# Two reorderings at the openings of a four-stage transformer kernel: value projections before the queries, router links between the projections

## The chip, the cores and the metric

The kernel runs on one core of one Trainium2 chip. The metric is the device time of one execution in microseconds (us). Five engines work side by side, each through its own instructions in order, and wait for one another on semaphores: TensorE (PE; its weight loads are shown as PEld), VectorE (DVE), ScalarE (ACT), GpSimd (POOL) and SyncE (SP, here only a queue that issues transfers).

## The reference, cut to what matters

Four layers run over 4 sequences of 512 tokens with 256 features, in float32: attention (32 query heads, 8 key/value heads of 64), a mixture of experts (8 experts of 176, the best 2 of 8, and a shared feed forward of 352), a latent attention (16 heads), a feed forward of 1024. Each has a layer norm ahead and one behind.

```python
q = (hidden_states @ q_w.T).reshape(b, s, NH, HD).transpose(0, 2, 1, 3)
k_r = hidden_states @ kr_w.T
...
c_kv = hidden_states @ down_w.T
k_c = c_kv @ upk_w.T
v = (c_kv @ upv_w.T).reshape(b, s, NKV, HD).transpose(0, 2, 1, 3)
...
shared = jax.nn.silu(x @ Ws_gate) * (x @ Ws_up) @ Ws_down
scores = jax.nn.softmax(x @ W_router, axis=-1)
topk_vals, topk_idx = jax.lax.top_k(scores, TOP_K)
onehot = jax.nn.one_hot(topk_idx, E, dtype=x.dtype)
combine = jnp.einsum('bsk,bske->bse', topk_vals, onehot)
```

## The kernel before, in words

Every layer is first laid out as a list of steps, in Python. Each engine then walks the same list and emits its own share of each step, so the list is the order on all five engines at once. A layer has a prologue (all that must stand before the first sequence's main loop), then the sequences one after another. The change touches two prologues only.

**Precision.** A float32 operand is split into a rounded high part (written by ACT) and a low part (DVE subtracts), and a product is three matmuls: high with high, low with high, high with low. So each matrix product is 6 matmuls of 512 columns here (two halves of the 256 features), and what leaves a PSUM bank for another product needs ACT first and then DVE.

**The first attention's prologue** (`attention_steps`, `early_prepared` and `late`). Steps that use a PSUM bank take the four `misc` banks in turn; step n waits until step n - 4 has given its bank back (`misc_free`). In order: `xT` (2 steps: normed tokens transposed), `key` 0 to 3 (one per 128 tokens: 6 matmuls on PE, then the rotation of positions: three multiplications on DVE, an addition on POOL), `keyT` 0 to 2 and `hold` (keys transposed, 4 transposes each; `keyT` is evicted by four ACT copies of 64x512 and two DVE subtractions, `hold` by one DVE copy into `wq_raw`), `query` 0 to 3 (as `key`), `queryT` 0 to 3, two `even` steps, `top` and `topT` for the first two groups of queries (row maxima, written to `mcol` by DVE and to `mrow` by DVE, an SP transfer of 4 KB and a POOL copy), `value` 0 to 3 (6 matmuls each, an ACT copy to `Vh`, a DVE subtraction to `Vl`), `keysplit` (four ACT copies and two DVE subtractions that finish the last key pair, out of `wq_raw`). Then the main loop begins: `unit` i (scores on PE, two exponentials on ACT, a subtraction on POOL) and `pv` (scores times values). Unit 2 is the first to need the second `topT`'s row of maxima (`m_moved`), and the score bank of unit 0. A `top` of one head is read by a DVE custom instruction (L1702).

**The feed forward's prologue** (`feed_forward_steps`, `build`). Weights come as 14 hidden tiles through a stage of three slots (SP loads a slot, ACT writes the high part, DVE the low part: step `weights`). The first three tiles are the shared expert's; tile 3 is the first routed one. `project` t is 12 matmuls on PE (gate and up) and a Silu on ACT, `product` t is on DVE, `high` and `low` t split the product, `down` t is 6 matmuls, two tiles behind. `router`, `routerT`, `logits`, `share`, `rank` work out the experts' weights for 512 tokens (small DVE links, one exponential), `combine` transposes the result on PE and DVE copies it to `cT`; `even` keeps the bank count even. Then SP's queue takes over: `store_weights(0)` waits for `combine`'s copy, writes 16 KB to DRAM, waits for that, and `spread_row` reads each expert's row back into 128 partitions (`f_rows`), five transfers for the first three routed tiles:

```python
if t == 6:
    store_weights(0)
for j in range(ROUTED):
    if j // 3 == t - 6:
        spread_row(0, j)
```

`product` 3 multiplies by such a row, and waits until all five have landed (`row_landed`). On DVE `low` 2 and `c_scale` (four multiplications) stand behind it. `c_scale` feeds `c_oproj`, 16 matmuls of the attention layer's last output projection, which stand on PE behind `down` 2.

Of the kernel before, what the change touches and what calls it, by code (L numbers as in the profile page):

```python
# [33 lines left out]
TT = SEQ // P  # L34
# [5 lines left out]
NH0, NKV0, HD0 = 32, 8, 64  # L40
# [218 lines left out]
def feed_forward_steps(nt, moe):  # L259

    counts = {}

    def build(tiles, begin_at, end_at, first=False):
        steps, items = [], 0

        def add(kind, *args, ring=False):
            nonlocal items
            steps.append((kind, args, items if ring else None))  # L290
            items += ring

        def carried_out(name):
            if name == "c_oproj":
                for k in range(KD):
                    add("c_oproj", k, ring=True)
            elif name == "c_yT":
                for c in range(2):
                    add("c_yT", c, ring=True)
                add("c_center")  # L300
            else:
                add(name)

        def opening(name):
            if name == "xT":
                for k in range(KD):
                    add("xT", k, ring=True)
            elif name in ("routerT", "logits", "combine", "even"):
                add(name, ring=True)
            else:  # L310
                add(name)

        def leaving(name):
            if name == "yT":
                for c in range(2):
                    add("yT", c, ring=True)
            else:
                add(name)

        def beside(t, slot):  # L320
            for name, place in PLACES[moe].items():
                if name in ("yT", "y_center", "residual"):
                    if end_at is not None and place == (t - end_at + 2, slot):
                        leaving(name)
                elif name.startswith("c_"):
                    if first and place == (t, slot):
                        carried_out(name)
                elif begin_at is not None and place == (t - begin_at, slot):
                    opening(name)

        def down(t):
            add("down", t)
            if t == nt - 1:
                add("leave")

        if tiles[0] == 0:
            opening("xT")
            add("weights", 0)
            add("c_recip")
            if moe:  # L340
                add("router")
                add("weights", 1)
                add("project", 0)
                opening("routerT")
                add("project", 1)
                opening("logits")
                opening("share")
            else:
                add("weights", 1)
        for t in tiles:  # L350
            beside(t, 0)
            if t >= 2:
                add("low", t - 2)
            beside(t, 1)
            if not (moe and tiles[0] == 0 and t < 2):
                add("project", t)
            if first and t + 2 < nt:
                add("weights", t + 2)
            beside(t, 2)
            beside(t, 3)  # L360
            add("product", t)
            if moe and tiles[0] == 0 and t == 0:
                opening("rank")
                opening("combine")
                opening("even")
            beside(t, 4)
            if moe and tiles[-1] == nt - 1 and t in (8, 9):
                add("next_center" if t == 8 else "next_norm")
            if t >= 1:
                add("high", t - 1)  # L370
            beside(t, 5)
            if t >= 2:
                down(t - 2)
            beside(t, 6)
        if tiles[-1] == nt - 1:
            add("low", nt - 2)
            add("high", nt - 1)
            down(nt - 2)
            add("low", nt - 1)
            down(nt - 1)  # L380
            if moe:
                for c in range(2):
                    add("y_kept", c, ring=True)
            else:
                leaving("yT")
                leaving("y_center")
                leaving("residual")
        counts[len(counts)] = items
        return steps

    prologue = build(range(AHEAD), None, nt + 2, first=True)
    opening = build(range(AHEAD, nt + AHEAD), AHEAD, nt + 2, first=True)
    body = build(range(AHEAD, nt + AHEAD), AHEAD, nt + 2)
    final = build(range(AHEAD, nt), None, nt + 2)
    if counts[0] % 2:
        raise ValueError("the prologue needs an even number of items")
    assert counts[1] % 2 == 0 and counts[2] % 2 == 0
    return prologue, opening, body, final, counts[0], counts[1] - counts[2], counts[2]
# [617 lines left out]
def attention_steps(latent, rslots, prep):  # L1016
# [29 lines left out]
    def add(kind, *args, ring=None):  # L1046
        n = None
        if ring:
            n = count[ring]
            count[ring] += 1  # L1050
        steps.append((kind, args, n))
        count["high"] += kind in HIGH
        count["topT"] += kind == "topT"

    def rope(kind, *args):

        n = count["m"]
        count["m"] += 1
        steps.append((kind, (*args, count["rope"]), n))
        count["rope"] += 1  # L1060

    def query_weights(p):
        return [] if latent else [lambda: add("wquery", p, ring="wquery")]

    def query(p):
        return [lambda c=c: rope("query", p, c) for c in range(TT * (2 if latent else 1))]

    def queryT(p):
        return [lambda i=i: add("queryT", p, i, ring="m") for i in range(HPAIR if latent else HPAIR // 2)]

    def tops(p, q):
        n = P * (q + 1)
        per = max(1, 512 // n)
        per = {1: 4, 2: 2, 3: 1, 4: 1}[q + 1]
        return [lambda h=h: add("top", p, q, tuple(range(h, h + per)), ring="m")
                for h in range(0, HPAIR, per)]

    def topT(p, q):
        return [lambda: add("topT", p, q, ring="m")]
# [11 lines left out]
    def run(fs):  # L1091
        for f in fs:
            f()
# [10 lines left out]
    def early_prepared():  # L1104

        center, norm = [lambda: add("center")], [lambda: add("norm")]
        xT = [lambda k=k: add("xT", k, ring="m") for k in range(KD)]
        keys = [lambda j=j: rope("key", j) for j in range(TT)]
        split = [lambda i=i: add("wsplit", i) for i in range(prep[0])]
        fold = [lambda i=i: add("fold", i) for i in range(prep[1])]  # L1110
        if not latent:
            return ([lambda: add("constants")] + center + split + fold[:2] + norm + fold[2:] + [lambda: add("tables")] +
                    xT + query_weights(0) + keys + [lambda h=h: add("keyT", h, ring="m") for h in range(NKV0 // 2 - 1)] +
                    [lambda: add("hold", NKV0 // 2 - 1, ring="m")] + query(0) + queryT(0))
        queries = query(0)
        return (center + split[:2] + fold[:2] + norm + xT + split[2:3] + fold[2:4] + keys + [lambda: add("cnorm")] +
                fold[4:] + split[3:] + queries[1::2][:2] + [lambda: add("hold", 0, ring="m")] + queries[1::2][2:] + queries[0::2] + queryT(0))

    def late():


        maxima = tops(0, 0) + topT(0, 0), tops(0, 1) + topT(0, 1)
        while count["m"] % 4:
            add("even", count["m"] % 4, ring="m")
        if latent:
            return [lambda: add("keysplit")] + maxima[0], maxima[1], [lambda: add("csplit")]
        values = [lambda j=j: add("value", j, ring="m") for j in range(TT)]
        return maxima[0], maxima[1], values + [lambda: add("keysplit")]

    run(early() if prep is None else early_prepared())  # L1130
    for part in late():
        run(part)
    assert count["m"] % 4 == 0
    prologue, before = steps, dict(count)
    units = [(p, q, g, k) for p in range(npair) for q in range(TT) for g in range(2) for k in range(q + 1)]
# [80 lines left out]
    opening = sequence(False, True)  # L1216
# [7 lines left out]
def attention(nc, tag, x, const, w, a):  # L1224
# [4 lines left out]
    latent = w["latent"]  # L1229
    prep = w.get("prep")  # L1230
    prologue, opening, body, final, before, later, count, NPAIR = attention_steps(latent, w["rslots"], prep and prep["counts"])
    NU, NG = count["unit"], count["evac"]
    none = dict.fromkeys(before, 0)
# [1054 lines left out]
```

## Time and profile before

| | us |
|---|---|
| median of 3 runs | 2021.38 |
| the three runs | 2013.08, 2024.52, 2021.38 |
| profiled execution, its own time | 2016.88 |
| its span, first to last instruction | 2015.1 |
| PE busy | 1819.1 (90%) |
| DVE, ACT, POOL busy | 1326.2, 1109.5, 897.8 |
| mean granted TensorE clock | 0.973 of full |

The first attention's prologue lies in the first 72 us of the span, the feed forward's prologue between 974 and some 1040 us. In between, and behind, PE is the busiest engine.

### The profile page before, as it was taken

How to read it: one execution, taken by the hardware profiler on the slowest of the kernel's cores; microseconds unless marked ns; L12 is line 12 of the kernel's file. 1: busy time of each engine (PE TensorE's matmuls, PEld its weight loads, DVE VectorE, ACT ScalarE, POOL GpSimd, SP SyncE). 2: the span in 40 equal slices, each digit the busy share in tenths (PEclk: the TensorE clock that was granted, in tenths of full speed). 3: DMA queues.
4: the chain of work that ended last, by engine and by line, in shares of the span. 5: the costliest groups of instructions: out<-in, count | busy, mean ns of one | idle time of the engine just before them, and what ended most of it. 6: DMA issues, size and time to landing. Idle time of an engine off the chain costs nothing. (4 is left out here: it accounts for less than half of the span.)

```text
span 2015.1 us, 28149 instructions
## 1 busy us (share of the span) xinstructions
PE 1819.1 (90%) x7937; PEld 1310.2 (65%) x7976; DVE 1326.2 (66%) x3072; ACT 1109.5 (55%) x2101; POOL 897.8 (45%) x754
## 2 busy tenths in 40 slices
PE   5888989899998899988799999899999899997997
PEld 3666656666665566665577877677667666764785
DVE  5667766877667776775476665658667566655665
ACT  2576766777676767767433232365465455564221
POOL 3476656776576665766100000256345345442000
PEclk8899999999999999999899999999999999998999
DMA  2001101111111001101421213000000000003000
GB/s 100 22 23 44 34 22 54 34 44 33 45 39 39 34 32 44 44 28 39 128 78 59 58 47 141 1 2 23 7 18 23 12 12 21 19 16 90 6 21 21
DMA packets 44605, 78.38 MB, mean 39 GB/s; under 512 B 14992, under 2 KB 17680, under 8 KB 43952
## 3 DMA queue, kind: packets, MB, share of 16 engines
q1 hardware_dynamic: 44464, 76.72, 12.1%
q8 instruction: 62, 1.02, 0.2%
q14 instruction: 79, 0.65, 0.1%
HBM read 73.34 MB, written 2.95 MB: 38 GB/s over the span
## 5 line engine op out<-in xcount | busy, mean ns | idle before, releaser
L1460 POOL TENSOR_TENSOR a_probs_l<-a_probs,a_probs_h 128x512 fp32r<-128x512 f32 x320 | 420.7, 1322 | 282.4 <-ACT a_probs L1531 164.1
L1460 POOL TENSOR_TENSOR lent_high<-a_probs,lent_high 128x512 fp32r<-128x512 f32 x160 | 207.9, 1299 | 255.5 <-ACT a_probs L1531 156.2
L1531 ACT ACTIVATE a_probs<-a_score 128x512 f32<-128x512 f32 x480 | 286.2, 596 | 26.9 <-POOL lent_high L1460 24.6
L1529 ACT ACTIVATE a_probs_h<-a_score 128x512 fp32r<-128x512 f32 x320 | 191.9, 600 | 170.6 <-PE a_score L1908 166.7
L577 ACT ACTIVATE f_sg<-f_gate 128x512 f32<-128x512 f32 x88 | 52.6, 598 | 260.9 <-PE f_gate L764 260.9
L1529 ACT ACTIVATE lent_high<-a_score 128x512 fp32r<-128x512 f32 x160 | 95.9, 600 | 153.2 <-PE a_score L1908 124.8
L1540 ACT ACTIVATE a_drow<-a_pv 1x512 f32<-1x512 f32 x192 | 113.0, 589 | 104.2 <-PE a_pv L1921 100.6
L1908 PE MATMUL a_score<-a_qa,a_keyh 128*128 128x512 f32 x320 | 135.7, 424 | 32.8 <-ACT a_probs L1531 26.2
L1877 PE MATMUL a_misc<-a_keyh,a_qa 128*128 128x512 f32 (+3 forms) x512 | 159.1, 397 | 6.5 <-DVE a_mcol L1702 4.6
L1702 DVE CUSTOM_DVE_ANT_0 a_misc<-a_misc,layer_mask_row 128x384 f32<-128x384 f32 (+1 forms) x256 | 153.9, 647 | 15.4 <-PE a_misc L1877 11.1
L1921 PE MATMUL a_pv<-a_probs_h,a_Vh 128*128 128x512 f32 x320 | 148.1, 463 | 9.2 <-POOL a_probs_l L1460 8.4
L1547 ACT ACTIVATE t_out<-a_pv 64x256 f32<-64x256 f32 x384 | 145.1, 378 | 7.0
L111 POOL TENSOR_TENSOR f_out_rstd<-f_out_var,all_minus_half 128x4 f32<-128x4 f32 x9 | 10.8, 1201 | 266.5 <-DVE f_out_var L106 266.5
L1908 PE MATMUL a_score<-a_mrow,a_keyl 65*128 65x512 f32 x320 | 127.9, 400 | 0.0
L1921 PE MATMUL a_pv<-a_probs_l,a_Vh 128*128 128x512 f32 x320 | 127.1, 397 | 0.0
L1921 PE MATMUL a_pv<-a_probs_h,a_Vl 128*128 128x512 f32 x320 | 127.0, 397 | 0.0
L1455 POOL TENSOR_TENSOR layer_rot<-layer_rot,a_crossed 128x512 f32<-128x512 f32 x80 | 104.5, 1316 | 46.0 <-DVE a_crossed L1658 40.6
L1921 PE MATMUL a_pv<-lent_high,a_Vh 128*128 128x512 f32 x320 | 119.3, 454 | 3.9 <-POOL lent_high L1460 3.8
L1877 PEld LDWEIGHTS a_misc<-a_keyh,a_qa 128*128 128x128 f32 x512 | 98.6, 204 | 31.8 <-DVE a_mcol L1702 14.3
L1932 PE MATMUL a_misc<-t_out,t_wo 128*128 128x512 f32 x240 | 111.6, 609 | 7.9 <-DVE t_out L1740 4.0
L1740 DVE TENSOR_TENSOR t_out<-t_out,a_rtile 128x512 f32<-128x512 f32 x60 | 96.0, 1600 | 34.4 <-DMA a_rtile<-a_recips 33.6
L1707 DVE TENSOR_REDUCE a_mcol<-a_misc 128x4 f32<-128x512 f32 (+1 forms) x144 | 93.5, 687 | 32.2 <-PE a_misc L1877 31.7
(252 smaller groups left out, 4640.0 us busy)
## 6 DMA issues: line engine op xcount, KB each, us to landing
a_rtile<-a_recips SPq DMA_DIRECT2D x120, 128.0 KB, 2.9
f_stage<-in_f_weights SPq DMA_DIRECT2D x22, 384.0 KB, 5.2
a_wq_raw<-in_a_query SPq DMA_DIRECT2D x16, 512.0 KB, 3.6
t_wo<-in_a_out SPq DMA_DIRECT2D x16, 512.0 KB, 3.6
t_wo<-a_recips SPq DMA_DIRECT2D x56, 128.0 KB, 2.9
f_rows<-f_weights_of_experts SPq DMA_DIRECT2D x16, 256.0 KB, 4.2
a_rowsums<-a_drow SPq DMA_DIRECT2D x192, 2.0 KB
t_out<-a_recips SPq DMA_DIRECT2D x4, 512.0 KB, 5.9
```

Of the source, the lines that this page charges most:

```text
L1455: nc.gpsimd.tensor_tensor(dst, dst, at(crossed, r % 2 * CW, (64, heads), (1, 64)), ALU.add).then_inc(rotated, 1)
L1460: nc.gpsimd.tensor_tensor(probs_l[:, i % 2, :], probs[:, i % WHOLE, :], probs_h[:, i % 3, :].bitcast(F32), ALU.subtract).then_inc(lows_rea ...
L1529: nc.scalar.activation(probs_h[:, i % 3, :], score[i % 2][:], ACT.Exp, scale=scale)
L1531: nc.scalar.activation(probs[:, i % WHOLE, :], score[i % 2][:], ACT.Exp, scale=scale).then_inc(probs_ready, 1)
L1540: nc.scalar.activation(drow[32 * slot:32 * slot + 1, :], bank[sums_at:sums_at + 1, :], ACT.Copy).then_inc(drow_done, 1)
L1547: ins = nc.scalar.activation(dst, v[:, odd::2, :], ACT.Copy)
L1702: nc.vector.tensor_tensor_reduce(bank, bank, w["mask_row"][:, 4 * P - n:4 * P], 1.0, MASKED, ALU.add, ALU.max, mcol[:, q, heads[0]:heads[0 ...
L1740: nc.vector.tensor_tensor(o, o, r, ALU.mult).then_inc(scaled, 1)
L1877: ins = nc.tensor.matmul(misc[i % 4][:, c * n:(c + 1) * n], qa[:, p % 2, h, q * P:(q + 1) * P], kh, start=not shared, stop=not shared or h ...
L1908: ins = nc.tensor.matmul(bank[:], st, mv, start=(t == 0), stop=(t == len(terms) - 1))
L1921: ins = nc.tensor.matmul(pvb[group % 2][:], vals(V, h, k), e, start=(k == 0 and t == 0), stop=(k == q and t == 2))
L1932: ins = nc.tensor.matmul(bank[:], st, out[:, p % 2, hp, :], start=(hp == 0), stop=(hp == HG - 1))
```

## The change

In the first attention's prologue the four `value` steps leave the end of the list: 0 and 1 go between the last `key` and the first `keyT`, 2 and 3 between the last `query` and the first `queryT`. `keysplit` keeps its place behind the last `topT`. The lists of the later sequences are as they were. In the feed forward's prologue `project` 0 goes ahead of `router` and `weights` 1, and `combine` and `even` go from behind `rank` to behind `project` 2 and `weights` 4, ahead of `product` 2.

```diff
@@ feed_forward_steps
             add("c_recip")
             if moe:
+                add("project", 0)
                 add("router")
                 add("weights", 1)
-                add("project", 0)
                 opening("routerT")
@@
             beside(t, 2)
+            if moe and tiles[0] == 0 and t == 2:
+                opening("combine")
+                opening("even")
             beside(t, 3)
             add("product", t)
             if moe and tiles[0] == 0 and t == 0:
                 opening("rank")
-                opening("combine")
-                opening("even")
@@ attention_steps, early_prepared
         if not latent:
+            keyT = [lambda h=h: add("keyT", h, ring="m") for h in range(NKV0 // 2 - 1)]
+            hold = [lambda: add("hold", NKV0 // 2 - 1, ring="m")]
+            queries, turned, W = query(0), queryT(0), query_weights(0)
+            V = [lambda j=j: add("value", j, ring="m") for j in range(TT)]
             return ([lambda: add("constants")] + center + split + fold[:2] + norm + fold[2:] + [lambda: add("tables")] +
-                    xT + query_weights(0) + keys + [lambda h=h: add("keyT", h, ring="m") for h in range(NKV0 // 2 - 1)] +
-                    [lambda: add("hold", NKV0 // 2 - 1, ring="m")] + query(0) + queryT(0))
+                    xT + W + keys + V[:2] + keyT + hold + queries + V[2:] + turned)
@@
-    for part in late():
-        run(part)
+    first, second, third = late()
+    run(first + second + third[-1:])
```

ACT at the end of the first attention's prologue, before, from the last `queryT` (`a_qa`) to the first exponentials of the main loop (`a_Vh` is a `value`, `a_keyh<-a_misc` a `keyT`, `a_keyh<-a_wq_raw` the `keysplit`):

```order
L1525 ACTIVATE a_qa<-a_misc 64x512
L1498 ACTIVATE a_Vh<-a_misc 128x4x2x64 x4
L1506 ACTIVATE a_keyh<-a_wq_raw 64x512 x4
L1529 ACTIVATE a_probs_h<-a_score 128x512
L1531 ACTIVATE a_probs<-a_score 128x512
```

ACT in the middle of the same prologue now, from the split of the query weights to the first `queryT`:

```order
L1496 ACTIVATE a_wqh<-a_wq_raw 128x1024
L1502 ACTIVATE a_Vh<-a_misc 128x4x2x64 x2
L1521 ACTIVATE a_keyh<-a_misc 64x512 x12
L1502 ACTIVATE a_Vh<-a_misc 128x4x2x64 x2
L1528 ACTIVATE a_qa<-a_misc 64x512
```

The four values have left the place behind the last `queryT`, where the `keysplit` now follows at once, and stand in two pairs around the `keyT` steps; PE and DVE move alike.

DVE in the feed forward's prologue, before, from the end of `rank` (`f_cmb`) to the first routed product (`lent_low` is a `weights`, `f_cT` the copy of `combine`, L680 a `low`, L695 the product with the rows):

```order
L667 SCALAR_TENSOR_TENSOR f_cmb<-f_cnt,f_ce 128x4x8
L674 COPY f_cT<-f_misc 8x512
L676 MEMSET f_pause 128x1
L618 TENSOR_TENSOR lent_low<-f_stage,lent_high 128x768
L689 TENSOR_TENSOR f_hg<-f_sg,f_up 128x512
L680 TENSOR_TENSOR f_hl<-f_hg,f_hh 128x512
L618 TENSOR_TENSOR lent_low<-f_stage,lent_high 128x768
L689 TENSOR_TENSOR f_hg<-f_sg,f_up 128x512
```

And now:

```order
L668 SCALAR_TENSOR_TENSOR f_cmb<-f_cnt,f_ce 128x4x8
L619 TENSOR_TENSOR lent_low<-f_stage,lent_high 128x768
L690 TENSOR_TENSOR f_hg<-f_sg,f_up 128x512
L681 TENSOR_TENSOR f_hl<-f_hg,f_hh 128x512
L619 TENSOR_TENSOR lent_low<-f_stage,lent_high 128x768
L675 COPY f_cT<-f_misc 8x512
L677 MEMSET f_pause 128x1
L690 TENSOR_TENSOR f_hg<-f_sg,f_up 128x512
```

Four DVE instructions now stand between the end of `rank` and the copy to `cT`. On PE the five transposes of `f_cmb` now stand behind `project` 2:

```order
L765 MATMUL f_up<-f_xTh,lent_high 128x512
L765 MATMUL f_up<-f_xTl,lent_high 128x512
L765 MATMUL f_up<-f_xTh,lent_low 128x512
L798 MATMUL f_misc<-all_ident,f_cmb 16x128 x4
L801 MATMUL f_misc<-all_ident,f_cmb 16x128
L840 MATMUL f_y<-f_hh,lent_high 128x512
```

Before, they stood ahead of it:

```order
L792 MATMUL f_misc<-all_ident,f_lt 128x128 x4
L797 MATMUL f_misc<-all_ident,f_cmb 16x128 x4
L800 MATMUL f_misc<-all_ident,f_cmb 16x128
L764 MATMUL f_gate<-f_xTh,lent_high 128x512
L764 MATMUL f_gate<-f_xTl,lent_high 128x512
```

## Rows read from the trace of the kernel before

**Rows 1.** PE in order of time, first attention's prologue: start, us, instruction, [idle before].

```profile
33.59 2.71 PE L1848 MATMUL a_misc<-all_ident,layer_rot 128*128 128x128 f32 x16 [3.01 <-POOL layer_rot L1455]
...
50.79 3.65 PE L1857 MATMUL a_misc<-all_ident,layer_rot 128*128 128x128 f32 x16 [4.77 <-POOL layer_rot L1455]
...
66.82 0.27 PE L1884 MATMUL a_misc<-all_ident,a_mcol 128*8 128x128 f32 x1 [0.97 <-DVE a_mcol L1707]
66.84 0.48 PE L1839 MATMUL a_misc<-a_wkeyh,a_xTh 128*128 128x512 f32 x1
...
72.44 0.39 PE L1908 MATMUL a_score<-a_qa,a_keyh 128*128 128x512 f32 x1
...
76.83 0.50 PE L1908 MATMUL a_score<-a_qa,a_keyh 128*128 128x512 f32 x1 [2.50 <-ACT a_probs L1531]
```

**Rows 2.** ACT in order of time, the same prologue.

```profile
34.25 7.25 ACT L1517 ACTIVATE a_keyh<-a_misc 64x512 fp32r<-64x512 f32 x12 [13.87 <-PE a_misc L1848]
...
73.13 2.54 ACT L1506 ACTIVATE a_keyh<-a_wq_raw 64x512 fp32r<-64x512 f32 x4
75.69 0.60 ACT L1529 ACTIVATE a_probs_h<-a_score 128x512 fp32r<-128x512 f32 x1
```

**Rows 3.** DVE in order of time, the same prologue.

```profile
36.68 1.39 DVE L1620 TENSOR_TENSOR a_keyl<-a_misc,a_keyh 64x512 fp32r<-64x512 f32 x2 [4.46 <-ACT a_keyh L1517]
...
67.19 0.28 DVE L1724 CAST a_mrow<-a_misc 8x128 fp32r<-8x128 f32 x1 [0.52 <-PE a_misc L1884]
...
77.11 0.57 DVE L1702 CUSTOM_DVE_ANT_0 a_misc<-a_misc,layer_mask_row 128x384 f32<-128x384 f32 x1
```

**Rows 4.** SP's queue and POOL in order of time, the second row of maxima.

```profile
63.15 5.01 SPq L1980 DMA_DIRECT2D a_mrow<-a_mrow  x2
...
67.26 1.04 POOL L1434 CAST a_mrow<-a_qa 64x1024 fp32r<-64x1024 f32 x1 [3.33 <-PE a_misc L1884]
```

**Rows 5.** DVE in order of time, a split that ran beside POOL.

```profile
123.37 3.53 DVE L1612 TENSOR_TENSOR a_wql<-a_wq_raw,a_wqh 128x1024 fp32r<-128x1024 f32 x1 [0.24 <-ACT a_wqh L1492]
```

**Rows 6.** Busy time by stretch: PE, PEld, DVE, ACT, POOL, granted clock, DMA.

```profile
79.00:82.40 3.40, 3.40 (x11) 2.60 (x10) 2.15 (x9) 2.03 (x5) 1.74 (x2) 0.51 0.22 87
```

**Rows 7.** PE in order of time, the feed forward's prologue.

```profile
979.48 0.80 PE L764 MATMUL f_gate<-f_xTh,lent_high 128*128 128x512 f32 x1 [3.19 <-DVE f_routerl L622]
...
994.50 1.01 PE L797 MATMUL f_misc<-all_ident,f_cmb 128*16 128x128 f32 x4 [5.53 <-DVE f_cmb L667]
...
999.06 0.39 PE L839 MATMUL f_y<-f_hh,lent_high 128*128 128x512 f32 x1
...
1008.97 7.11 PE L805 MATMUL f_misc<-t_out,t_wo 128*128 128x512 f32 x16
```

**Rows 8.** DVE in order of time, the feed forward's prologue.

```profile
994.16 0.19 DVE L667 SCALAR_TENSOR_TENSOR f_cmb<-f_cnt,f_ce 128x32 f32<-128x32 f32 x1
995.54 0.68 DVE L674 COPY f_cT<-f_misc 8x512 f32<-8x512 f32 x1 [1.20 <-PE f_misc L797]
996.16 0.94 DVE L618 TENSOR_TENSOR lent_low<-f_stage,lent_high 128x768 fp32r<-128x768 f32 x1
...
997.63 0.67 DVE L680 TENSOR_TENSOR f_hl<-f_hg,f_hh 128x512 fp32r<-128x512 f32 x1
...
1004.30 0.68 DVE L689 TENSOR_TENSOR f_hf<-f_sg,f_up 128x512 f32<-128x512 f32 x1
1005.12 0.69 DVE L695 TENSOR_TENSOR f_hg<-f_hf,f_rows 128x512 f32<-128x512 f32 x1
...
1006.33 2.49 DVE L703 TENSOR_TENSOR t_out<-t_out 128x512 f32<-128x512 f32 x4
```

**Rows 9.** SP's queue in order of time, the experts' weights stored and spread.

```profile
996.25 0.30 SPq L861 DMA_DIRECT2D f_weights_of_experts<-f_cT  x1
997.73 2.23 SPq L873 DMA_DIRECT2D f_rows<-f_weights_of_experts  x5
```

**Rows 10.** Transfers issued from 999.5 us: KB each, us to landing (the fifth).

```profile
f_rows<-f_weights_of_experts SPq DMA_DIRECT2D x1, 64.0 KB, 5.6
```

## The prediction

> **What bounds the kernel now.** I read the profile's shares of busy time first: PE is busy 90% of the span, but that is an average, so each of the two places that change was read by itself, engine by engine in order of time, and then the waits.
>
> In the first attention's prologue no engine is full; a chain sets the time. It runs through the rotation on DVE and POOL (PE waits 3.01 us ahead of the key transposes and 4.77 us ahead of the query transposes for POOL's last addition, [rows 1]), the evictions, the maxima, then the four values from 66.84 to 72.44 [rows 1], and on ACT the keysplit, 73.13 to 75.67 [rows 2]. Only then comes the first exponential, at 75.69, though its scores began at 72.44. Unit 2 starts at 76.83 after a wait of 2.50 for ACT [rows 1]. So the end of this prologue is bound by ACT behind the values.
>
> In the feed forward's prologue PE waits 5.53 us for rank's last link before the transposes at 994.50 [rows 7]. Less visible is SP's chain: cT is copied until 996.22, stored at 996.25, the five row transfers are issued from 997.73 [rows 8, 9]. The fifth goes out last in the 2.23 us, near 999.5, and takes 5.6 us to landing [rows 10]: 1005.1. The product that needs it begins at 1005.12, 0.14 after its input ended at 1004.98 [rows 8]. The rows land just as they are needed, with no slack. Behind that product stand low 2 and c_scale, until 1008.82, and c_oproj begins on PE at 1008.97 [rows 7, 8].
>
> **The change, attention.** Values 0 and 1: 12 matmuls. The four values took 72.44 - 66.84 = 5.60 us, so a pair takes 2.8. PE is free from 30.58 to 33.59: they end near 33.4 and the key transposes start as before. Value 1's ACT copy (0.6, as other copies of 512 columns) ends near 34.0; the first key copy begins at 34.25 [rows 2]. DVE idles 4.46 us before 36.68 [rows 3], which hides both subtractions. Cost 0, by a margin of 0.2; without that cover each 0.1 us of a late value would move the 7.25 us of key copies by as much. Values 2 and 3 go where PE idles from 46.02 to 50.79: 2.8 of 4.77, cost 0. Their banks are given back by queries 0 and 1, before that.
>
> What goes at the end: PE reaches unit 0's scores right behind the last topT, at 67.1 and not 72.44. The keysplit's ACT copies now run behind the last query copy, while the maxima are on PE and DVE, and are hidden. The first exponential can start at 68.0 (scores take 0.9 to be ready), its pair ends at 69.1. What is late next is unit 2: it needs the second row of maxima. DVE writes that at 67.47; SP's second transfer of two goes out at 67.5 [rows 3, 4]. The trace shows no landing for it. The nearest row is the 16 KB store, 996.25 to the next issue at 997.73, so 1.5 us [rows 9]: 69.0. I take unit 2 at 69.3, against 76.83: **-7.5**. Bounds: -7.7 if ACT decides, -6.5 if this transfer takes 2.8.
>
> The Trainium skill (DMA: Bandwidth & Descriptors, Anatomy of one DMA) puts a transfer's fixed cost at about 2.0 us, setup and completion. By that the row would land at 69.5, and this term would be -7.3.
>
> DVE must do the keysplit's two subtractions (1.4) before the first custom maxima. They read two SBUF tiles while POOL copies for the same topT until 68.3 [rows 4]; a split of this sort took 3.53 us beside POOL [rows 5]. Even if it waits for POOL and ends at 69.7, the maxima start 7.4 earlier than 77.11 [rows 3], so this does not shorten the gain.
>
> Two clock effects. The same 16 transposes took 2.71 us at 33.59 and 3.65 at 50.79 [rows 1]; with the idle time filled the second may come nearer to the first: -0.5, bounds 0 and -0.9. From 79.0 to 82.4 PE was busy throughout at a granted clock of 0.51, that is at 1.2 and not 2.4 GHz [rows 6], after the idle 2.50 us. With that idle mostly gone the stretch may go: -1.7 if all, 0 if it moves elsewhere; I take -1.0. Attention in sum: **-9.0**. From there on all is driven by what came before, with no clock of its own, so I let the shift stand to the end.
>
> **The change, feed forward.** Project 0 no longer waits for the router's split: under -0.4, I take -0.35 (the first weights' split ends at 979.05, not 979.43; 979.48 in [rows 7]). Rank ends at 994.0. Project 2 now fills PE's idle time, which begins at 994.50 - 5.53 = 988.97: its weights' split stands on DVE ahead of product 0 and rank's links, some 3 us before rank's end, so it can start near 991; its 12 matmuls and the five transposes took 4.6 us together (994.50 to 999.06), so both are done by 996. Down 0 then needs low 0 on DVE. DVE's order after rank is a weights split (0.87), product 1 (0.60), low 0 (0.60), a weights split (0.87) and only then the cT copy; these steps are read from the starts in [rows 8]. Low 0 is done at 996.1, down 0 starts at 996.2 against 999.06: PE is 2.8 ahead.
>
> But the cT copy ends at 994.0 + 2.94 + 0.68 = 997.6 against 996.22: 1.4 later. SP's whole chain follows it: store 997.7, rows landed 1006.5. The product with the rows, 0.69, low 2, 0.6, and c_scale, 2.49, bring c_oproj to 1010.4 against 1008.97. So PE, 2.8 ahead, waits first at down 2 (for low 2, some 3 us) and again at c_oproj. The 2.8 is lost and the term is **+1.4**. Bounds: if the fifth transfer, the smallest, lands 2 us sooner when issued at another moment, c_oproj starts 0.6 earlier than before (-0.6); if the rows did not bind, -2.8.
>
> A row to weigh here: PE was granted 0.51 at 79.0, after 2.50 us of idling [rows 1, 6]. The new wait at down 2 is as long, so c_oproj may meet a stretch at 1.2 GHz. Such a stretch of 3.4 us costs 1.7, the upper bound +3.1. The Trainium skill says the same in general (TensorE: Matmul & The Clock Gate, Why this matters for your kernels): idle gaps between bursts of matmuls bring the lower clock back. By it the term is +3.1 rather than +1.4, and it speaks against this half of the change. I keep +1.4, since PE's other idle time at 989 to 994 shrinks at the same time.
>
> **Sum:** -9.0 + 1.4 = **-7.6 us**, made on the profiled execution of 2016.9 (span 2015.1 and 1.8 around it): 2009.3. The median shown is 4.5 above that execution. The four executions known average 2019.0, which I take as the base: 2019.0 - 7.6 = 2011.4, rounded to **2012**. The runs spread by 11 us, 0.6%; 0.5% (10 us) is about what a measurement of this kernel can tell from no change.
>
> **Rivals.**
> - *The rows don't bind.* The store's chain has slack that the 0.14 us gap hides, and PE keeps its 2.8. Then -9.0 - 2.8 = -11.8: 2007. For it: the gap may be a plain semaphore's delay. Against: 999.5 + 5.6 meets 1005.12 too well.
> - *The clock gives it back.* Opening gains are real, but low stretches reappear at other places: the -1.5 for the clock becomes 0 and c_oproj pays 1.7. Then -7.5 + 3.1 = -4.4: 2014.6; with one more such stretch 2016. For it: the low clock of [rows 6] came right behind an idle time, and the change moves idle times as much as it removes them.
> - *Slower: the row transfers slip.* Place: row_landed before the first routed product. Everything behind it on DVE, c_scale and c_oproj moves one for one. It decides against the kernel if the landing moves from 1005.1 past 1014.1 (9.0 later, where 1.4 is counted), as when five transfers meet the stage loads again. At 19 us later the result is 2029. Nothing in the rows asks for that.
>
> **How the numbers follow.** Forecast 0.50 (2007 to 2015 with its bounds and the spread of the base, 4 either way), rows don't bind 0.15, clock 0.30, slower 0.05. The range takes in the rivals' times with the base's spread: 2004 to 2020. Faster by over 0.5%: most of the second case and a fifth to a quarter of the first, some of the third by spread alone, 0.27; slower 0.05; within, 0.68.
>
> **What would show it.** Right: the first exponential near 68, unit 2 near 69.3, the first custom maxima near 69; key copies still at 34.25. In the feed forward, relative to its start: down 0 some 2.8 earlier, the store 1.4 later, a wait on PE before down 2, c_oproj's start 1.4 later. Wrong: key copies later than 34.5; unit 2 held beyond 70.3; no wait at down 2; a main loop whose total busy clock differs by more low stretches than the gain is worth.

## The result and the profile after

The changed kernel takes 2010.14 us (median of four runs, 2006.03 to 2010.87), beside 2022.24 for the kernel before on the same chip: ratio 0.995, 95% interval [0.9927, 0.9974]. Timed once more in twelve runs it takes 2008.82 (2003.03 to 2018.78) beside 2017.91: 0.997 [0.995, 0.999]. The ratios are not those of the medians, which lie 12.1 and 9.1 us apart; the two ratios give 10.1 and 6.1 us, and the forecast was 7.6. The profiled execution took 2010.46 us, span 2008.7.

PE in order of time, first attention's prologue, after (start, us, instruction, [idle before]):

```profile
33.31 1.94 PE L1852 MATMUL a_misc<-all_ident,layer_rot 128*128 128x128 f32 x16 [0.25 <-POOL layer_rot L1459]
...
50.52 2.77 PE L1861 MATMUL a_misc<-all_ident,layer_rot 128*128 128x128 f32 x16 [1.99 <-POOL layer_rot L1459]
...
66.26 0.27 PE L1888 MATMUL a_misc<-all_ident,a_mcol 128*8 128x128 f32 x1 [0.88 <-DVE a_mcol L1711]
66.38 0.47 PE L1912 MATMUL a_score<-a_qa,a_keyh 128*128 128x512 f32 x1
...
68.80 0.47 PE L1912 MATMUL a_score<-a_qa,a_keyh 128*128 128x512 f32 x1 [0.45 <-ACT a_probs L1535]
```

The key transposes start where they did (33.31, before 33.59), since values 0 and 1 fit into the idle time that was 3.01 [rows 1] and is 0.25. The scores follow the last topT at once: 66.38, before 72.44. Unit 2 starts at 68.80 instead of 76.83.

ACT in the same prologue, after:

```profile
33.10 0.60 ACT L1502 ACTIVATE a_Vh<-a_misc 128x512 fp32r<-128x512 f32 x1 [0.78 <-PE a_misc L1843]
33.98 1.20 ACT L1521 ACTIVATE a_keyh<-a_misc 64x512 fp32r<-64x512 f32 x2 [0.28 <-PE a_misc L1852]
...
51.19 0.59 ACT L1528 ACTIVATE a_qa<-a_misc 64x512 fp32r<-64x512 f32 x1 [2.01 <-PE a_misc L1861]
...
55.96 2.53 ACT L1510 ACTIVATE a_keyh<-a_wq_raw 64x512 fp32r<-64x512 f32 x4
67.36 0.60 ACT L1533 ACTIVATE a_probs_h<-a_score 128x512 fp32r<-128x512 f32 x1 [8.87 <-PE a_score L1912]
67.85 0.59 ACT L1535 ACTIVATE a_probs<-a_score 128x512 f32<-128x512 f32 x1
```

Value 1's copy is over at 33.70, before the key copies can begin; the keysplit has moved from 73.13 [rows 2] into ACT's idle time; the first exponential starts at 67.36, where 75.69 stood.

DVE in the same prologue, after:

```profile
66.63 0.28 DVE L1728 CAST a_mrow<-a_misc 8x128 fp32r<-8x128 f32 x1 [0.52 <-PE a_misc L1888]
66.95 2.02 DVE L1633 TENSOR_TENSOR a_keyl<-a_wq_raw,a_keyh 64x512 fp32r<-64x512 f32 x2
69.00 0.57 DVE L1706 CUSTOM_DVE_ANT_0 a_misc<-a_misc,layer_mask_row 128x384 f32<-128x384 f32 x1
```

PE in the feed forward's prologue, after:

```profile
970.89 1.94 PE L777 MATMUL f_misc<-all_ident,all_xn 128*128 128x128 f32 x8 [2.31 <-DVEq L593]
...
987.90 0.50 PE L765 MATMUL f_gate<-f_xTh,lent_high 128*128 128x512 f32 x1 [2.57 <-DVE lent_low L619]
...
990.86 0.60 PE L798 MATMUL f_misc<-all_ident,f_cmb 128*16 128x128 f32 x4
...
992.84 0.50 PE L840 MATMUL f_y<-f_hh,lent_high 128*128 128x512 f32 x1 [1.27 <-DVE f_hl L681]
...
1002.81 0.50 PE L840 MATMUL f_y<-f_hh,lent_high 128*128 128x512 f32 x1 [1.32 <-DVE f_hl L681]
1005.31 7.10 PE L806 MATMUL f_misc<-t_out,t_wo 128*128 128x512 f32 x16 [0.83 <-DVE t_out L704]
```

DVE there, after:

```profile
993.57 0.67 DVE L675 COPY f_cT<-f_misc 8x512 f32<-8x512 f32 x1
...
1001.47 0.69 DVE L696 TENSOR_TENSOR f_hg<-f_hf,f_rows 128x512 f32<-128x512 f32 x1 [2.61 <-DMA f_rows<-f_weights_of_experts]
1002.08 0.68 DVE L681 TENSOR_TENSOR f_hl<-f_hg,f_hh 128x512 fp32r<-128x512 f32 x1
1002.68 2.49 DVE L704 TENSOR_TENSOR t_out<-t_out 128x512 f32<-128x512 f32 x4
```

And SP's queue there, after:

```profile
994.27 0.31 SPq L862 DMA_DIRECT2D f_weights_of_experts<-f_cT  x1
995.75 2.22 SPq L874 DMA_DIRECT2D f_rows<-f_weights_of_experts  x5
```

The first transposes of this prologue (`xT`) start at 970.89; before they started at 974.34. Counted from there, down 0 comes 2.77 us sooner (21.95 behind, before 24.72), the store 1.47 later (23.38, before 21.91), and c_oproj 0.21 sooner (34.42, before 34.63). PE now waits three times (2.57, 1.27, 1.32) and 0.83 at c_oproj. In before it had one wait in this stretch, 5.53 [rows 7], and none from there to c_oproj. The new waits add up to 5.99 us, so what PE gained ahead of down 0 it gave back before c_oproj.

From unit 2 to `xT` no instruction was moved, yet this part took 897.51 us before and 902.09 after. Busy time by stretch, PE, PEld, DVE, ACT, POOL, granted clock, DMA, in before:

```profile
76.83:974.34 897.51, 807.19 (x3448) 561.96 (x3449) 626.72 (x1357) 634.43 (x1223) 583.19 (x462) 0.98 0.12 37
```

The same part in after:

```profile
68.80:970.89 902.09, 813.09 (x3448) 564.85 (x3449) 627.44 (x1357) 634.82 (x1223) 582.27 (x462) 0.97 0.12 37
```

The same 3448 matmuls took 5.9 us longer at a granted clock of 0.97 instead of 0.98; DVE, ACT and POOL agree within 1 us. Whether the change does this, or each execution comes out differently, needs more profiles.

### The profile page after: what moved, and what is told of

Same layout as the page of the kernel before. It is cut to its first block and busy times, and to the rows that moved or that the text cites. A ratio compares the mean times of both kernels' runs of the same rounds, so it can differ in the third digit from the quotient of the medians.

```text
span 2008.7 us, 28187 instructions
## 1 busy us (share of the span) xinstructions
PE 1826.2 (91%) x7976; PEld 1312.0 (65%) x7976; DVE 1323.0 (66%) x3072; ACT 1110.5 (55%) x2101; POOL 898.2 (45%) x754
## 5 line engine op out<-in xcount | busy, mean ns | idle before, releaser
L1744 DVE TENSOR_TENSOR t_out<-t_out,a_rtile 128x512 f32<-128x512 f32 x60 | 96.7, 1612 | 35.2 <-DMA a_rtile<-a_recips 34.4
```

Source lines behind the costliest of these rows:

```text
L1744: nc.vector.tensor_tensor(o, o, r, ALU.mult).then_inc(scaled, 1)
```

## The experiments

| kernel | us, median (runs) | before beside it | ratio, 95% |
|---|---|---|---|
| e1 attention only | 2011.06 (12) | 2018.02 | 0.9963 [0.9948, 0.9977] |
| e2 feed forward only | 2016.82 (12) | 2018.02 | 0.9999 [0.9978, 1.0019] |
| e3 combine behind rank | 2010.62 (12) | 2018.02 | 0.9963 [0.9942, 0.9984] |
| e4 combine later | 2008.14 (1) | 2018.02 | |
| e5 all values first | 2016.50 (10) | 2018.50 | 0.9977 [0.9948, 1.0006] |
| e6 keysplit early | 2014.03 (10) | 2018.50 | 0.9976 [0.9957, 0.9995] |
| e7 c_scale earlier | 2004.97 (6) | 2018.50 | 0.9927 [0.991, 0.9945] |
| e8 e6 and e7 together | 2011.02 (11) | 2018.50 | 0.9955 [0.9935, 0.9975] |
| e11 changed kernel again | 2008.82 (12) | 2017.91 | 0.997 [0.995, 0.999] |
| e12 e7 again | 2009.85 (12) | 2017.91 | 0.9954 [0.9935, 0.9973] |

Single runs of one kernel lie 7 to 27 us apart where there are ten or more (e1 6.8, e5 27.2, most 15 to 20), so a question of 2 us is not answered by these medians. It is answered by positions in the profile. All in us; the last three columns are differences:

| profile | unit 2 | xT | xT - unit 2 | c_oproj - xT | end - c_oproj |
|---|---|---|---|---|---|
| before | 76.83 | 974.34 | 897.5 | 34.63 | 1006.1 |
| e9 before again | 76.34 | 976.26 | 899.9 | 35.35 | 1013.0 |
| e10 before again | 75.41 | 976.22 | 900.8 | 36.24 | 1004.9 |
| e2 | 76.65 | 976.50 | 899.9 | 35.06 | 1000.8 |
| after | 68.80 | 970.89 | 902.1 | 34.42 | 1003.4 |
| e11 after again | 69.13 | 967.62 | 898.5 | 34.90 | 1003.4 |
| e1 | 68.76 | 967.38 | 898.6 | 35.20 | 1009.4 |
| e3 | 69.10 | 969.79 | 900.7 | 35.37 | 1003.7 |
| e4 | 66.91 | 964.39 | 897.5 | 35.53 | 1006.4 |
| e5 | 71.37 | 972.58 | 901.2 | 35.15 | 1003.6 |
| e6 | 68.68 | 970.26 | 901.6 | 34.88 | 1006.6 |
| e7 | 66.78 | 966.39 | 899.6 | 32.52 | 1004.6 |
| e8 | 67.85 | 974.52 | 906.7 | 32.04 | 1011.3 |
| e12 | 69.86 | 967.48 | 897.6 | 32.96 | 1008.4 |

Part of the scatter at unit 2 has nothing to do with the change: the key transposes start anywhere from 30.2 to 34.3 us, and only in e5 does the order of the steps delay them. Counted from their start, unit 2 comes 43.2 to 43.3 us later in the four profiles with the old opening. With the new one it is 35.4 to 35.6 in five (after, e3, e4, e8, e12) and 36.6 in four (e1, e6, e7, e11). The opening therefore gains 7.7 or 6.6 us. The 1.1 between the two groups goes with the clock of the scores just ahead of unit 2: granted 1.00 in the first group (2.4 GHz), 0.50 in the second (1.2 GHz).

**e1, the attention's half alone.** Of the change only the part in `attention_steps`; the edit is against the changed kernel, as are those of e3 to e7.

```diff
-                add("project", 0)
                 add("router")
                 add("weights", 1)
+                add("project", 0)
@@
-            if moe and tiles[0] == 0 and t == 2:
-                opening("combine")
-                opening("even")
@@
                 opening("rank")
+                opening("combine")
+                opening("even")
```

> The attention half alone, the feed forward's prologue as before. My theory: unit 2's scores start near 68.8 us as in the changed kernel, and all that the two kernels differ by in the end comes from here and from where the low clock falls. Ratio to before 0.995, the same as the whole change within 0.002. Feed forward prologue, from its first transpose to the start of c_oproj: 34.6 us, as before. Rival (the feed forward half carries the gain): ratio 0.999 or above.

Unit 2 at 68.76 and a ratio of 0.9963 [0.9948, 0.9977]: the attention's half alone brings a gain clear of the noise, and the changed kernel's 0.995 and 0.997 lie on either side of it.

**e2, the feed forward's half alone.** The same edit the other way round, on the kernel before.

> The feed forward half alone, the attention's prologue as before. My theory: down 0 some 2.8 us earlier, then a wait on PE for the expert rows, from first transpose to c_oproj 34.4 us (before 34.6), ratio to before 1.000 within 0.002. Rival (PE's head start survives): 31.8 us and ratio 0.9985. Rival (my own blind figure): 36.0 us and ratio 1.0007.

Ratio 0.9999 [0.9978, 1.0019], neither gain nor loss, though an interval of 4 us either way does not exclude 1.4. The position is sharper: c_oproj starts 35.06 behind xT, inside what the order of before shows (34.63, 35.20, 35.35, 36.24, mean 35.4). With the forecast loss of 1.4 it would be near 36.8, and it is not.

**Why not.** The prediction had read the fifth row transfer as landing 5.6 us after its issue [rows 10], just when its reader began. DVE ahead of this reader, in before:

```profile
1000.70 0.69 DVE L680 TENSOR_TENSOR f_hl<-f_hg,f_hh 128x512 fp32r<-128x512 f32 x1
1003.42 0.96 DVE L618 TENSOR_TENSOR lent_low<-f_stage,lent_high 128x768 fp32r<-128x768 f32 x1 [2.04 <-ACT lent_high L562]
1004.30 0.68 DVE L689 TENSOR_TENSOR f_hf<-f_sg,f_up 128x512 f32<-128x512 f32 x1
```

DVE waited 2.04 for ACT's split. And ACT ahead of it, in before:

```profile
1002.06 0.60 ACT L577 ACTIVATE f_sg<-f_gate 128x512 f32<-128x512 f32 x1 [2.35 <-PE f_gate L764]
1002.55 0.84 ACT L562 ACTIVATE lent_high<-f_stage 128x768 fp32r<-128x768 f32 x1
```

ACT waited 2.35 for PE's gate matmuls. So it was PE, with no idle time from 994.50 on, that set when the product with the rows began, and the rows lay there already. Where the reader really waits for the rows, as after does with [2.61 <-DMA], the same 64 KB transfer shows another time. First the answer for after, transfers issued from 997.0 to 998.2 us (KB each, us to landing):

```profile
f_rows<-f_weights_of_experts SPq DMA_DIRECT2D x1, 64.0 KB, 3.9
```

In e1, which has the order of before and does not wait:

```profile
f_rows<-f_weights_of_experts SPq DMA_DIRECT2D x1, 64.0 KB, 5.7
```

It is 3.9 in after and e4 and 4.0 in e2, which wait, and 5.6 and 5.7 in before and e1, which don't. From the first of the five issues to the product it is 5.72, 5.72 and 5.79 in after, e4 and e2, and 7.39 and 7.50 in before and e1. The other two profiles of before have 7.53 (e9) and 8.79 (e10). In the traces that don't wait, the landing shown is the start of the reader. The chain of the rows had a slack of 7.39 - 5.72 = 1.7 us in before, enough for the 1.47 by which the store moved. The store shows the same from the other side: c_oproj starts 10.98 to 11.24 us behind it in after, e2, e4, e5, e6 and e11, where the rows are waited for, and 12.7 to 14.1 in before, e1, e9 and e10, where they are not.

**e3, combine directly behind rank.** Project 2 as in the changed kernel, but with `combine` behind it so early that DVE copies cT ahead of its split and product.

```diff
-            if not (moe and tiles[0] == 0 and t < 2):
+            if not (moe and tiles[0] == 0 and t < 3):
                 add("project", t)
@@
-            if moe and tiles[0] == 0 and t == 2:
-                opening("combine")
-                opening("even")
@@
                 opening("rank")
+                add("project", 2)
+                opening("combine")
+                opening("even")
```

> The changed kernel, but project 2 stands right behind rank in the list and combine right behind it, ahead of weights 3. PE still does project 2 first, and DVE copies to cT at once after rank. If the chain store, rows, product, c_scale sets c_oproj, the copy comes some 2 us earlier and c_oproj starts 1.0 us earlier relative to the first transpose (33.4 us), then bound by PE, since low 0 moves back by 1.6. If the rows don't bind, nothing changes (34.4) or it gets later by 1.6 with low 0.

A miss: 35.37 instead of 33.4. DVE in e3:

```profile
992.37 0.68 DVE L675 COPY f_cT<-f_misc 8x512 f32<-8x512 f32 x1 [2.08 <-PE f_misc L798]
```

PE in e3:

```profile
987.48 0.80 PE L765 MATMUL f_gate<-f_xTh,lent_high 128*128 128x512 f32 x1 [2.57 <-DVE lent_low L619]
...
995.18 0.50 PE L840 MATMUL f_y<-f_hh,lent_high 128*128 128x512 f32 x1 [2.74 <-DVE f_hl L681]
```

The copy now waits 2.08 us for the transposes, which stand behind project 2 on PE, and low 0 waits behind the copy. PE then waits 2.74 before down 0. The work that the changed kernel does in this wait has only been put behind it. Not all of the miss is the order: project 2 and the transposes took 4.25 us in this profile, the first 2 us at a granted clock of 0.50, where after took 2.96 at 1.00. e2, e5 and e6 had the same low clock there and came to 34.9 to 35.2, so the order by itself costs some 0.3.

**e4, combine one step later still.** `combine` and `even` go behind `product` 2, so that the store slips more.

```diff
+            beside(t, 3)
+            add("product", t)
             if moe and tiles[0] == 0 and t == 2:
                 opening("combine")
                 opening("even")
-            beside(t, 3)
-            add("product", t)
```

> The changed kernel with combine one DVE instruction later, behind product 2. If the row chain binds c_oproj, the copy to cT ends 0.6 us later and c_oproj starts 0.6 us later (35.0 us from the first transpose), one for one. If it doesn't bind: 34.4 as in the changed kernel.

c_oproj starts 35.53 behind xT, where 35.0 was expected. It is 1.1 later than in after, but in e4 project 2 ran at the low clock. Against e2, e5 and e6, which share that clock (mean 35.0), it is 0.5 later, for a copy to cT that moved by 0.6. DVE waits 3.20 us for the rows, and PE 1.91 before down 2, where after waits 1.32. Beyond the slack the rows do bind, so the rule in the prediction was right and the starting point wrong.

**e5, all values ahead of the keys' transposes.**

```diff
-                    xT + W + keys + V[:2] + keyT + hold + queries + V[2:] + turned)
+                    xT + W + keys + V + keyT + hold + queries + turned)
```

> All four values stand ahead of the first keyT, none between the queries and queryT. My theory is that the place matters, since only about 3 us of PE's idle time lie ahead of the key transposes: the two extra values (2.8 us of matmuls, three ACT copies' worth less) push the key transposes from 33.3 to about 36 us and everything behind them as much, so that unit 2 starts at 71.4 instead of 68.8 and the time is 2 to 3 us above that of the changed kernel. The rival, that any place ahead of the maxima does, expects unit 2 at 68.8 still and no difference.

As the theory has it: PE in e5,

```profile
35.28 2.23 PE L1852 MATMUL a_misc<-all_ident,layer_rot 128*128 128x128 f32 x16
...
52.52 3.65 PE L1861 MATMUL a_misc<-all_ident,layer_rot 128*128 128x128 f32 x16 [4.76 <-POOL layer_rot L1459]
```

The key transposes start at 35.28 with no idle time before them, unit 2 at 71.37, 2.6 later than in after. The query transposes take 3.65 us again behind an idle time of 4.76, as in before (3.65 behind 4.77 [rows 1]). In after they take 2.77 behind 1.99, and in e1, e6, e7 and e11 1.94 behind 2.0, as in e1:

```profile
49.39 1.94 PE L1860 MATMUL a_misc<-all_ident,layer_rot 128*128 128x128 f32 x16 [2.03 <-POOL layer_rot L1458]
```

This does not shorten the path by as much, since ACT's copies of the queries follow one another from 51.19 on in after, 0.67 behind the first transpose, and 0.67 behind it in e1 too. From the first query transpose to DVE's cast of the second row of maxima it is 16.40 us in before, 16.68 in e5, 16.11 in after and 16.34 in e1. The filled idle time is thus worth 0.1 to 0.3 on the path, where the prediction took 0.5 for it, with bounds of 0 and 0.9. The medians do not tell e5 from its neighbours.

**e6, the keysplit ahead of the tops.**

```diff
-    run(first + second + third[-1:])
+    run(third[-1:] + first + second)
```

> The keysplit goes ahead of the two tops, so that DVE does its two subtractions while it waits for POOL and PE and not behind the last row of maxima. If what remains at the opening is bound by DVE (keysplit 66.95 to 68.97, then the first custom maxima at 69.00), the first custom maxima come near 67 and unit 2 starts up to 1 us earlier. If it is bound by ACT's exponentials (the first at 67.36), as I think, unit 2 stays at 68.8 within 0.3 and the total moves by 0 to -1 us, too little to be seen.

DVE in e6:

```profile
57.30 1.38 DVE L1633 TENSOR_TENSOR a_keyl<-a_wq_raw,a_keyh 64x512 fp32r<-64x512 f32 x2 [0.30 <-ACT a_keyh L1510]
...
67.45 0.57 DVE L1706 CUSTOM_DVE_ANT_0 a_misc<-a_misc,layer_mask_row 128x384 f32<-128x384 f32 x1 [1.52 <-PE a_misc L1881]
```

The two subtractions take 1.38 again, where they took 2.02 in after beside POOL's copy (66.69 to 67.72). The custom maxima start at 67.45, and DVE has 1.52 us to spare. Unit 2 stays, 68.68, as expected. But e6 alone doesn't show what binds it, neither DVE nor the exponentials that I had named: PE had no wait at unit 2 in e6, where the stretch before unit 2, in the same columns as above, shows a granted clock of 0.50 (1.2 GHz):

```profile
65.30:68.60 3.30, 3.30 (x9) 2.08 (x9) 0.93 (x3) 1.08 (x2) 1.49 (x2) 0.50 0.01 1
```

Where it is 1.00, unit 2 starts 2.16 or 2.17 us after the start of DVE's cast of the second row of maxima, in after, e3, e4, e5, e8 and e12 alike, and 0.95 after the second exponential, which in before needed only 0.65 (76.18 to 76.83). e8 has the early keysplit at the full clock and the same 2.16, so DVE's keysplit does not bind. Both remaining distances are the same in all six profiles, so these do not separate the exponentials from the row's transfer; only the 0.65 of before speaks for the transfer, 1.9 us from the end of the cast. It was not tested by itself.

**e7, the early combine and c_scale in DVE's wait.** In after DVE waits 2.61 us for the rows while c_scale, which needs none of them, stands behind.

```diff
-        "c_scale": (4, 1),
+        "c_scale": (3, 1),
@@
+            if moe and tiles[0] == 0 and t == 2:
+                opening("combine")
+                opening("even")
             if first and t + 2 < nt:
                 add("weights", t + 2)
             beside(t, 2)
-            if moe and tiles[0] == 0 and t == 2:
-                opening("combine")
-                opening("even")
```

> Feed forward: combine and even stand directly behind project 2, ahead of weights 4, so that DVE copies cT some 0.87 us earlier, and c_scale (2.49 us on DVE) goes from behind the product with the rows to ahead of it, into DVE's wait of 2.61 us for them. If c_oproj waits for the rows only through DVE's order, as I think, its start comes 34.42 - 0.87 - 1.2 = 32.4 us behind the first xT instead of 34.42 (down 2 then takes over as what ends last), and the total gains about 2 us on the changed kernel. If the clock takes such gains back, c_oproj starts earlier and the total does not move.

DVE in e7:

```profile
990.85 2.48 DVE L704 TENSOR_TENSOR t_out<-t_out 128x512 f32<-128x512 f32 x4
...
996.06 0.69 DVE L696 TENSOR_TENSOR f_hg<-f_hf,f_rows 128x512 f32<-128x512 f32 x1 [1.26 <-DMA f_rows<-f_weights_of_experts]
```

PE in e7:

```profile
997.41 0.50 PE L840 MATMUL f_y<-f_hh,lent_high 128*128 128x512 f32 x1 [0.44 <-DVE f_hl L681]
...
998.91 1.45 PE L806 MATMUL f_misc<-t_out,t_wo 128*128 128x512 f32 x3
```

c_oproj starts 32.52 behind xT and needs no wait, against 34.42: 1.9 of the 2.0 expected are there. The copy to cT ends 0.9 earlier (it starts 21.78 behind xT, before 22.68 in after), and the other 1.0 is c_scale, by these positions; the two edits were not timed apart.

**e8, e6 and e7 together.**

> The changed kernel with the early keysplit, the early combine and the early c_scale together. Expected are the sum of the two: c_oproj 32.4 us behind the first xT, unit 2 at 68.5 to 68.8, and a total of about 2008, 2 us below the changed kernel and 0.993 of the kernel before. If low stretches of the clock take it back, 2010 and no difference from the changed kernel.

c_oproj is 32.04 behind xT, unit 2 at 67.85. But its profiled execution took 2019.67: 906.7 us from unit 2 to xT and 1011.3 from c_oproj to the end, the largest and nearly the largest of the table, in code whose order is that of all others. Its median of 2011.02 is no better than that of the changed kernel, where 2008 was expected.

**e9 and e10, the kernel before again; e11, the changed kernel; e12, e7 again.**

> The kernel before, unchanged, once more, for a second profile of its main loop. Before took 897.5 us from unit 2 to the feed forward's first transposes in its first profile, the changed kernel 902.1. If the difference is the change's own (its opening leaves the clock in another state), this one comes near 897.5 again; if it is the scatter of one kernel from one execution to the next, it can come anywhere between 896 and 903.

> The kernel before, unchanged, a third time, with the same question as the run ahead of it: 897.5 again, or a scatter of several us.

> The changed kernel once more, timed in more rounds than at first. If the 4.6 us that its main loop lost to that of before are its own, the profile shows near 902 from unit 2 to the first transposes of the feed forward; if they are scatter, less, and the median stays near 2010, 8 to 9 us below the kernel before.

> The kernel with the early combine and the early c_scale once more, beside the changed kernel on the same chip. By the profile it should be 1.9 us faster than the changed kernel, since c_oproj started 32.5 us behind the first transposes instead of 34.4. The first timing had it 5 us faster; if that was scatter, the two medians come within 2 to 3 us.

From unit 2 to xT before takes 897.5, 899.9 and 900.8, and the changed kernel 902.1 and 898.5. The mean over the four profiles with the old opening is 899.5, over the nine with the new one (without e5) 900.3, and single values reach from 897.5 to 906.7. What looked like 4.6 us given back is scatter of one kernel from one execution to the next. Its size goes with PE alone; e8, the slowest, from unit 2 to xT:

```profile
67.85:974.52 906.67, 815.50 (x3449) 566.40 (x3449) 627.89 (x1354) 635.00 (x1223) 581.83 (x462) 0.97 0.11 36
```

PE's busy time is 815.50, 8.3 above before's, and those of DVE, ACT and POOL are within 1.4. e12 has c_oproj 32.96 behind xT, so the early combine and c_scale together move it 2.4 us forward (mean of e7, e8 and e12 32.5; of the changed order in after, e2, e5, e6 and e11 34.9). In the times this is not settled: e7 had 0.9927, e12 0.9954, the changed kernel 0.995 and 0.997. Both pairs of ratios lean the same way, by 3 and 5 us, but the intervals of each pair overlap, and the medians of e12 and e11, on the same chip, lean the other way (2009.85 against 2008.82).

## Why the prediction was right, and which step was not

The forecast was -7.6 us and 2012. The ratios give -10.1 and -6.1.

- **Key transposes and key copies stay, values cost nothing where they go:** right. 33.31 and 33.98, against 33.59 and 34.25.
- **Unit 2 at 69.3 instead of 76.83, -7.5:** right. It came at 68.80; over all profiles the mean is 68.4 (nine) against 76.3 (four), -7.9, and counted from the key transposes -7.7 or -6.6. Of what is late next I had named the second row's transfer, with 1.5 us from the 16 KB store. The rows point to 1.9, if it is the transfer that unit 2 waits for. This is nearer to the fixed cost of about 2.0 us that the Trainium skill (DMA: Bandwidth & Descriptors, Anatomy of one DMA) states for a transfer issued by GpSimd; this one was issued by SyncE. Two side figures of the prediction leave out the 0.3 us that its 69.3 adds to the landing: with it a landing at 69.5 gives -7.0 and not -7.3, and the bound of -6.5 is -6.2.
- **First custom maxima near 69, the keysplit stretched beside POOL at no cost:** right. 69.00, and e6 and e8 show that nothing is to be had there for unit 2.
- **Clock of the query transposes, -0.5:** right in sign. The transposes themselves are 0.9 shorter in after and 1.7 in e1, e6, e7 and e11, but on the path 0.3 and 0.1 are left, since ACT's copies set the pace. It is part of unit 2's earlier start, and where the 1.7 was gained, the scores ahead of unit 2 ran at 1.2 GHz and unit 2 came 1.1 later.
- **The low stretch at 79 to 82.4 goes, -1.0:** the stretch is gone, the gain is not shown. From 76.8 to 86 us the granted clock is 0.81 in before, e9 and e10 and 1.00 in after. But in e2, which has the old opening, it is 1.00 too, so the stretch differs from one execution to the next. The part behind unit 2 is 899.5 before and 900.3 after on average, with a scatter larger than the term. The shift at xT is 975.8 to 968.8, -7.1, where -9.0 was forecast.
- **Project 0 earlier, -0.35; down 0 2.8 earlier; store 1.4 later:** right. 0.2, 2.77 and 1.47.
- **"The rows land just as they are needed, with no slack": this is the step that failed**, and with it the term of +1.4. The slack was 1.7 us. The term measured -0.2 between the two first profiles, -0.5 over the means (35.4 for the old order, 34.9 for the new) and 0 in e2's time. The wait before down 2, forecast near 3 us, is 1.32, 1.7 less, as the rows landed 1.7 earlier than the prediction had them. I had leaned on a gap of 0.14 us and on a landing time that is itself taken from the reader's start, and had not asked why DVE idled 2.04 us two instructions earlier.
- **c_oproj may meet the lower clock after a wait on PE, up to +3.1:** not seen. Its 16 matmuls take 7.10 us behind waits of 1.32 and 0.83, before 7.11 [rows 7]. The wait of 3 us that the term assumed did not come either, so it was not put to the test at this place. The Trainium skill (TensorE: Matmul & The Clock Gate, Why this matters for your kernels) has idle gaps bring the lower clock back. Behind waits of 1.32 and 0.83 the trace does not show it; behind the 2.57 us ahead of project 2 it does in six profiles of ten (granted 0.50 in e2, e3, e4, e5, e6 and e12, 1.00 in after, e7, e8 and e11).

Of the rivals, that the rows don't bind was half true: they did not bind before and do now, so that neither 2.8 was gained nor 1.4 lost. That the clock gives it back is seen in part: in four profiles of nine a low stretch just ahead of unit 2 takes 1.1 of the opening's gain, and the -1.0 for the clock does not show at xT. Its other half, a c_oproj that pays 1.7, is not seen. The rows did not slip. That the total met the forecast is partly luck, since two misses cancel: by the means the shift at xT is 1.9 short of its -9.0 and the feed forward 1.9 better than its +1.4, and the scatter of the unchanged parts is larger than either.

## What to carry to other kernels

Before you say that a transfer binds, look at what its reader waited for: a reader with no wait for the transfer shows only that it landed earlier, and one instruction upstream an idle time names the engine that really sets the pace. Move work to where the engine is idle, but only as much as fits: two values ahead of the key transposes were free, and four delayed unit 2 by 2.6 us. When an engine must wait for a transfer, put ahead of the wait what doesn't need it, and judge a gain of 2 us by positions in several profiles, since here single runs of one kernel lie up to 27 us apart. And when a faster clock shortens an instruction, ask whether anything waited for its end: the query transposes became up to 1.7 us shorter, and the path behind them at most 0.3.

## What the runs showed of the hardware

- Two DVE subtractions that read two SBUF tiles took 1.38 us alone and 2.02 beside a POOL copy that also reads SBUF. The Trainium skill (SBUF — State Buffer, Who interferes with whom) has the pair of ports that DVE and GpSimd share as an exclusive lock, held by whichever began first, for a DVE instruction with two SBUF inputs beside a GpSimd one that reads SBUF. The trace agrees: POOL's copy began first (66.69), took 1.03 us as its first one (62.18) had, and ended at 67.72; a pair of 1.38 us that ends at 68.97 begins at 67.59, within 0.13 of that.
- The same 16 transposes of 128 columns took 1.94 (e1), 2.77 (after) and 3.65 us (before and e5), at a granted clock of 1.00 (2.4 GHz), 0.67 (1.2 GHz for part of them) and 0.50 (1.2 GHz). The idle time ahead of them was 2.0, 2.0 and 4.8, so the clock that PE finds behind 2 us of idling differs between executions of code that is the same up to there.
- 3448 matmuls in an unchanged order took from 807.2 to 815.5 us of busy time in different profiles. This is as large as the whole effect of the change, and it is part of why runs of one kernel spread over 7 to 27 us.
